# Turning the quantised rows of a feed-forward layer: eight PE transposes and a copy, or one transposing DMA

## The diff under test

`hq` is turned by one `dma_start_transpose` from SBUF to SBUF, issued on ScalarE's queue behind the second gate's tanh. The eight transposes on TensorE, their wait for `x1_made`, and ScalarE's copy of the bank are gone. `down` waits for the DMA's 16 counts. The DMA waits for `hq_made` and for the down projection of the pair before, which reads the same `hq_t`. The wait for `x1_made` is put in front of `scores2` of a later pair.

```diff
             @each_pair
             def scores2(p):
+                if p >= 2:
+                    pe.wait_ge(s["x1_made"], due(p - 2))
                 pe.wait_ge(s[f"ctx_t_in2{p % 2}"], due_half(p, 32))
                 scores(p, 2)
...
             @each_pair
-            def turn_hq(p):
-                pe.wait_ge(s["hq_made"], due(p))
-                pe.wait_ge(s["x1_made"], due(p + 3))
-                t16 = bank(2)[:].bitcast(BF16)
-                for c in range(IC):
-                    mm = pe.transpose(t16[:, c * P:(c + 1) * P], hq[:, c * P:(c + 1) * P], ident16[:])
-                mm.then_inc(s["hq_t_mm"], 1)
-
-            @each_pair
             def down(p):
-                pe.wait_ge(s["hq_t_made"], due(p))
+                pe.wait_ge(s["hq_t_made"], due(p, 16))
...
                 up_1(t - 5)
-                turn_hq(t - 6)
                 turn_prob2_0(t - 4)
...
             @each_pair
-            def copy_hq_t(p):
-                act.wait_ge(s["hq_t_mm"], due(p))
-                act.copy(hq_t[:], bank(2).bitcast(BF16)).then_inc(s["hq_t_made"], 1)
+            def turn_hq(p):
+                act.wait_ge(s["hq_made"], due(p))
+                if p >= 1:
+                    act.wait_ge(s["down_mm"], due(p - 1))
+                act.dma_start_transpose(out=hq_t[:], in_=hq[:]).then_inc(s["hq_t_made"], 16)
...
             def step(t):
-                copy_hq_t(t - 12)
                 copy_k2_t(t - 9)
...
                 gate_tanh1(t - 10)
+                turn_hq(t - 11)
                 copy_v(t - 6)
```

More of the change, by code:

```diff
@@ L160, in perceiver_kernel @@
             "gate_mm1", "up_mm1", "tanh_made1", "gated1", "hidden_made1", "hmax_made",
-            "qh_made", "sd_made", "h_rounded", "hq_made", "hq_t_mm", "hq_t_made",
+            "qh_made", "sd_made", "h_rounded", "hq_made", "hq_t_made",
             "down_mm", "y_made", "wabs01_made", "wabs2_made", "wsum01_mm", "wsum2_mm",
```

## What the kernel has to compute

```python
def _quant_act(x):
    s = jnp.max(jnp.abs(x), axis=-1, keepdims=True) / 127.0 + EPS
    xq = jnp.clip(jnp.round(x / s), -128.0, 127.0)
    return (xq, s)

def _qlinear(x, w):
    wq, ws = _quant_weight(w)
    xq, xs = _quant_act(x)
    y = jnp.einsum('bsi,oi->bso', xq, wq)
    return y * xs * ws

x = x + cross_attention(_layernorm(x), context)     # x: 32 x 64 x 256, context: 32 x 1601 x 256
x = x + latent_attention(_layernorm(x))
h = _layernorm(x)
gate = jax.nn.silu(_qlinear(h, w_gate))             # w_gate, w_up: 1024 x 256
up = _qlinear(h, w_up)
return x + _qlinear(gate * up, w_down)              # w_down: 256 x 1024
```

## Baseline

| | |
|---|---|
| time, median of 3 | 484.48 us (484.25 to 484.50) |
| the profiled execution's own time | 484.87 us |
| its span | 483.1 us |
| PE busy | 442.0 us, 92% |
| VectorE busy | 284.5 us, 59% |
| ScalarE busy | 217.3 us, 45% |
| DMA queue of the loads and stores | 72.2% of 16 engines' span |
| share of PE in the chain that ended last | 82% |

### Its profile

The page is one execution under the profiler, slowest core; times in us unless marked ns, Lnnn a source line. Parts: engine busy times, 40 slices in busy tenths (PEclk is TensorE's granted clock), DMA queues, the critical chain, the costliest instruction groups (busy, mean ns, idle before and its releaser), DMA issues.

```text
span 483.1 us, 11130 instructions
## 1 busy us (share of the span) xinstructions
PE 442.0 (92%) x4580; PEld 301.8 (62%) x4596; DVE 284.5 (59%) x668; ACT 217.3 (45%) x426; POOL 93.2 (19%) x154
## 2 busy tenths in 40 slices
PE   1789599999999999999999999999999999999553
PEld 1465447585766767585857677675858586676332
DVE  1203173567775757666657667576666566777663
ACT  2142615363645445362726454454626273544422
POOL 0000150225030303121130303030211203032110
PEclk9979989999999999999999999999999999999776
DMA  8999949997786869695978869686959787300000
GB/s 261 378 346 343 379 146 391 372 322 278 268 282 235 298 199 319 232 338 192 346 240 278 309 209 304 217 295 240 321 194 326 256 297 280 121 14 1 12 12 22
DMA packets 62738, 119.28 MB, mean 247 GB/s; under 512 B 13792, under 2 KB 24672, under 8 KB 62304
## 3 DMA queue, kind: packets, MB, share of 16 engines
q1 hardware_dynamic: 62688, 118.58, 72.2%
HBM read 116.46 MB, written 2.10 MB: 245 GB/s over the span
## 4 chain that ended last, share of the span: by engine, by line
PE 82%; SPq 6%; DVE 4%; DMA 4%; ACT 2%; issue 1%; POOL 1%; DVEq 0%
PE PS L402 18%; PE PS L382 17%; PE PS L368 8%; PE PS L374 7%; PE PS L413 6%; PE PS L393 4%; PE PS L594 4%; PE PS L408 3%; SPq L195 3%; PE PS L569 3%; PE PS L362 3%; PE PS L651 3%; DMA w_raw<-in_w_up 2%; DMA ctx_t_sb<-in_ctx_t 2%; PE PS L643 2%; PE PS L529 1%
## 5 line engine op out<-in xcount | busy, mean ns | idle before, releaser
L382 PE MATMUL PS<-ctx_t_sb,qk_t 128*64 128x512 f32 (+1 forms) x512 | 96.6, 509 | 1.7 <-ACT qk_t L998 1.4
L1170 POOL TENSOR_TENSOR rstd<-var_eps,minus_half 128x1 f32<-128x1 f32 x48 | 27.9, 582 | 259.1 <-DVE var_eps L717 259.1
L1012 ACT ACTIVATE prob<-PS,minus_max 128x1665 f32<-128x1665 f32 x16 | 26.4, 1650 | 95.1 <-DVE minus_max L747 95.1
L742 DVE TENSOR_REDUCE max<-PS 128x1 f32<-128x1665 f32 x16 | 30.3, 1892 | 53.1 <-PE PS L382 53.1
L382 PEld LDWEIGHTS PS<-ctx_t_sb,qk_t 128*64 128x64 f32 x512 | 31.3, 138 | 48.4 <-issue 42.8
L402 PE MATMUL PS<-rows_sb,prob_t 128*64 128x256 f32 x512 | 60.7, 379 | 0.0
L402 PEld LDWEIGHTS PS<-rows_sb,prob_t 128*64 128x64 f32 x512 | 36.7, 137 | 25.6 <-issue 9.4
L1066 ACT ACTIVATE prob<-prob 128x512 f32<-128x512 f32 x16 | 10.1, 630 | 55.8 <-DVE prob L794 55.8
L185 POOL TENSOR_TENSOR k_heads<-k_t,consts_sb 128x512 f32<-128x512 f32 x16 | 17.7, 1103 | 82.0 <-ACT k_t L1056 82.0
L402 PE MATMUL PS<-rows_end_sb,prob_t 128*64 128x256 f32 x256 | 30.3, 379 | 0.0
L393 PE MATMUL PS<-consts_sb,prob 128*128 128x128 f32 x208 | 29.5, 282 | 0.8 <-ACT prob L1012 0.8
(11 more groups left out here) (130 smaller groups left out, 899.7 us busy)
## 6 DMA issues: line engine op xcount, KB each, us to landing
ctx_t_sb<-in_ctx_t SPq DMA_DIRECT2D x96, 512.0 KB, 7.7
rows_sb<-in_ctx_rows SPq DMA_DIRECT2D x64, 512.0 KB, 6.2
rows_end_sb<-in_ctx_rows SPq DMA_DIRECT2D x32, 512.0 KB, 5.2
ctx_t_sb<-in_ctx_t SPq DMA_DIRECT2D x32, 65.0 KB, 7.0
x_ln<-in_x SPq DMA_DIRECT2D x16, 128.0 KB, 8.7
mixed_sb<-in_ctx_tail SPq DMA_DIRECT2D x32, 64.0 KB, 4.8
last_sb<-in_ctx_last SPq DMA_DIRECT2D x32, 64.0 KB, 7.3
x_res<-in_x SPq DMA_DIRECT2D x16, 128.0 KB, 7.6
```

Of the source, the lines that this page charges most:

```text
L382: mm = pe.matmul(PS[half(b), at:at + hi - lo], q_t[:, d, half(b)], ctx_t_sb[p % 2][b][:, d, lo:hi], start=(d == 0), stop=(d == DC - 1))
L742: dve.tensor_reduce(max1[:], PS[:, 0:KEYS], AX.X, ALU.max).then_inc(s["max_made"], 1)
L1012: act.activation(prob[:], PS[:, 0:KEYS], ACT.Exp, bias=minus_max[:], scale=1.0 / D ** 0.5, accum_out=sum1[:]).then_inc(s["exp_done"], 1)
L1170: pool.tensor_tensor(rstd[n][:], var_eps[n][:], minus_half[:], ALU.pow).then_inc(s[f"rstd_made{n}"], 1)
```

## A guess before measuring

The prediction took TensorE, busy for 92% of the span, as the bound. It summed 484.5 us, 22 us net for the queue hold and 4 us for the landing to about 510 us, range 475 to 565 us.

## Timing with the edit

Slower: a run takes 4.6% more time than it did.

The changed kernel takes 506.36 us (503.66 to 510.5, 4 runs) against 484.37 us for the kernel before (4 runs): a ratio of 1.046, 95% interval 1.0427 to 1.0493. It is slower by 22 us. The profiled execution took 506.27 us, with a span of 504.5 us.

What follows compares the result with a forecast made beforehand.

Steps and rivals of the forecast that it cites:

- Step 1: ScalarE's queue behind the tanh: the issue holds ScalarE 2.5 us, net 1.4 us lost in each of 16 steps, 22 us.
- Step 2: Ahead of the down projection: the DMA's landing makes it wait 1 us in a quarter of the steps, 4 us.
- Step 3: TensorE: eight transposes taken off it gain 0.61 us in a step, 9.8 us over 16 pairs.
- Step 4: Kernel's end: a DMA of over 2 us replaces 1.86 us of transpose waiting and a 1.01 us copy, nearly even.

## Afterwards

### Why the prediction came near, and which of its terms were wrong

The forecast of 510 us and the way it went held (measured 506.36 us), but the two largest terms of the sum changed places.

**The main cause.** TensorE waits for the landing of the transposing DMA. It is issued about 8 us before TensorE reaches the down projection in the step, and beside the loads of the context it lands after 9.3 us in the median (up to 11.4). With those loads cut it lands in 2.9 us and the changed kernel takes 479.8 us, 1.1% less than the same kernel with transposes on TensorE under the same cut (485.0 us). With the loads in place and the down projection moved behind three further stages of TensorE's step it takes 487.2 us instead of 506.4: the same DMAs, the same traffic, and 19 of the 22 us are gone.

**The account of the steady steps.** Eleven steps take 313.2 us in the changed kernel. With the turning left out altogether, the down projection reading a constant tile, a step takes 26.02 us, so eleven take 286.2 us. The DMA thus costs 27.0 us:

- 18.0 us of TensorE's idle time in front of the down projection, 0.76 to 3.15 us in every step;
- 1.9 us because the down projection's matmuls no longer start under the end of the ones ahead of them, as they did by 0.17 us in the kernel before;
- 6.6 us behind the four longest waits (2.02 to 3.15 us), 1.65 us each, where the granted clock averaged 0.57 to 0.62 for 4 us; behind the seven shorter waits it stayed at 1.00 and nothing was lost;
- 0.5 us for issues that held ScalarE too long, 0.4 us of it for one of 1.94 us.

The first three come from the late landing, 26.5 us. Against all this stand 4.9 us gained by taking the transposes away (11 times 0.45). The difference is 22 us.

**Step 1, the hold of ScalarE's queue: wrong.** The prediction let the issue begin when the tanh ends, so that a hold of h us would delay TensorE by h - 0.5, and took h = 2.5 us: 2.0 us lost and 0.6 us gained in each of 16 steps, 22 us net. The issue took 1.34 us in the median and cost 0.5 us in eleven steps, since the queue starts it while the engine is still busy with earlier work: in a typical step it began 0.37 us before the tanh did. There 0.37 us, the tanh's 0.73 us and the 0.5 us for which ScalarE idled anyway hide about 1.6 us of issue. The kernel before with such a DMA added to every step, whole otherwise, took 486.5 us against 484.6. The mechanism is real beyond that bound: with the loads cut, a single issue of 2.20 us lengthened its step by 0.65 us.

**Step 2, the landing: right in kind, far too small.** The prediction gave it 4 us, a wait of 1 us in a quarter of the steps. It was 26.5 us, with a wait in every step. It had a row near the right size before it: a load of half the bytes that took 7.6 us to land behind others. It read that as the bad case, while for this DMA it was the normal one, because in each step it is issued in the midst of the loads. By the Trainium skill, page "DMA: Bandwidth & Descriptors", section "Issuing engines are not separate DMA queues", DMAs of all issuing engines run on the same 16 DMA engines and interleave; the runs agree, with 9.3 us beside the other queue's loads and 2.9 us without them. The drop of TensorE's clock after a long wait, 6.6 us, was in no term.

**Step 3, what leaves TensorE: too large.** 9.8 us were counted for the transposes, from 0.61 us of a row in each of 16 steps. The step shortened by 0.45 us, which is 7.2 us over 16. The row's 0.61 us overlaps its neighbours; from the start of the transposes to the start of the next matmuls there were 0.44 us in the same trace.

**Step 4, the end of the kernel: right in sum.** The DMA instead of transposes and copy was called nearly even there. Behind the last steady mark (the exponential of the cross attention of the last pair) the kernel took 69.2 us before and 69.1 us after. In the last pair, from the start of the instruction that writes the quantised rows to the down projection, it took 2.89 us before and 3.54 us after, 0.65 us more; the rest of the part made up for it.

So the sum was 32 us for the queue, less 9.8 us gained, plus 4 us for the landing, 26 us. What the traces show in the steady steps is 0.5 us for the queue, 4.9 us gained and 26.5 us for the landing, 22 us. That the time agreed is luck: the first error stood in for the second.

### What to carry to other kernels

Moving a turn from a compute engine to a DMA exchanges busy time for latency: compare the time from issue to use with the landing time of DMAs issued *at that moment of the step*, beside the loads, not with the landing on a free queue. If it does not fit, put other ready work between the issue and the use, here 2.5 us of it won back 19 of 22 us, or leave the work where it was. Add to a missed wait what the engine's clock loses after it, and take the worth of removed work from start to start of the work around it, not from the busy time of its row.

### What the hardware showed

- A transposing DMA of 128 x 1024 bf16 from SBUF to SBUF held ScalarE's queue for 1.25 us at the least, 1.34 us in the median and 2.20 us in the worst case seen, where the plain DMAs on SyncE's queue took 0.35 to 0.70 us by line in the median and 3.2 us at most. It landed after 2.9 us in the median with few loads about and after 9.3 us beside the full ones, 11.4 us at most.
- Its 16 issues made 16,896 packets for 4.20 MB, some 250 bytes each, and took 4.9% of the 16 engines' span, where the loads took 70.2% for 118.58 MB: per byte about twice as much (1.17% against 0.59% for a MB).
- An issue can run ahead of and under the compute instruction in front of it in program order: it started 0.37 us before the tanh did. The instruction behind it waits until it is done: the copies behind the issues of 1.57, 1.94 and 2.20 us started 0.04 to 0.05 us after their ends.
- A transposing DMA that nobody reads, added to every step of the kernel before, made it 0.5% slower. The eleven steady steps of its trace take that up only in small part (291.5 against 291.1 us), 0.26 us of it in the two steps with issues of 1.67 and 1.69 us; 1.7 us stand ahead of the first of them (124.6 against 122.8 us), but that point moves between 122.2 and 124.9 us from trace to trace of the kernels here, so where the rest lies stays open.
